# Splitting weights in pieces of 512 columns beside an attention phase

### Which function is being tuned?

```python
x = x + L0_xattn(ctx_1024, ctx_1024, layernorm(x), mask, Wk, bk, Wv, bv, Wq, bq, Wo, bo)   # 16 heads of 16
x = x + L0_ffn(layernorm(x), ...)      # causal attention, then 8 experts, top 2: w1 [8,256,1024], w2 [8,1024,256]
x = x + L1_xattn(layernorm(x), ctx_1024, Wq, ...)                                           # Wq [256,256]
x = x + L1_ffn(layernorm(x), w_gate, w_up, w_down)     # int32 weights, 256 x 768, scaled by 1/127
...
# inside L0_xattn
scores = einsum('bqhd,bkhd->bhqk', qh, kh)
scores = where(mask, scores, -inf)
attn = softmax(scores, axis=-1)
ctx = einsum('bhqk,bkhd->bqhd', attn, vh)
```

### What does the change do?

The units of splitting become smaller, most of them 512 columns wide instead of 2048. By the loops of the diff they are 64 for the experts, 1 for the query weights, and 4 + 4 + 3 for the last layer: 76 where there were 20. Raw and split buffers become eight of each, of 512 columns, in the same memory. Four units are loaded ahead; the others are loaded in 26 groups, two or three in each, and each group stores the units that were fetched two groups before it. GpSimd's steps for a unit stay as they were.

```diff
+SPLITS = 8
...
-        raw_in, pair_out = ([c.sem(f"{n}{p}") for p in range(2)] for n in ("raw_in", "pair_out"))
+        raw_in, pair_out = ([c.sem(f"{n}{p}") for p in range(SPLITS)] for n in ("raw_in", "pair_out"))
         buffers = Arena(spare)
-        raws = [buffers.take([P, 2048]) for _ in range(2)]
-        prepared = [buffers.take([P, 2, 2048], F16) for _ in range(2)]
-        assert len(prep) < G_ALL - 3
+        raws = [buffers.take([P, 512]) for _ in range(SPLITS)]
+        prepared = [buffers.take([P, 2, 512], F16) for _ in range(SPLITS)]
+        span, ahead = G_ALL - 6, 4
+        fetch = {G: range(ahead + (G - 1) * (len(prep) - ahead) // span, ahead + G * (len(prep) - ahead) // span)
+                 for G in range(1, span + 1)}
+        fetch[0] = range(ahead)
...
             def raw_load(i):
                 src, n, dst, scale, integer = prep[i]
-                if i >= 2:
-                    sp.wait_ge(pair_ready, i - 1)
+                if i >= SPLITS:
+                    sp.wait_ge(pair_ready, i - SPLITS + 1)
...
             if not causal:
-                raw_load(0)
-                raw_load(1)
+                for i in fetch[0]:
+                    raw_load(i)
...
                 if not causal:
-                    if 3 <= G < len(prep) + 3:
-                        pair_store(G - 3)
-                    if 2 <= G - 1 < len(prep):
-                        raw_load(G - 1)
+                    for i in fetch.get(G - 2, ()):
+                        pair_store(i)
+                    if G >= 1:
+                        for i in fetch.get(G, ()):
+                            raw_load(i)
...
+    def pieces(src, dst, take, width, scale, integer):
+        src, wide = chunks(src), src.shape[1]
+        for first in range(0, src.shape[1], take):
+            for at in range(0, wide, width):
+                to = first * wide + at
+                prep.append((src[:, first:first + take, at:at + width], take * width,
+                             dst[:, :, to:to + take * width], scale, integer))
+
     for e in range(E_N):
-        prep += [(chunks(a["w1"][e]), 2048, ew[e, 0], WSCALE, False), (chunks(a["w2"][e]), 2048, ew[e, 1], WSCALE, False)]
+        pieces(a["w1"][e], ew[e, 0], 1, 512, WSCALE, False)
+        pieces(a["w2"][e], ew[e, 1], 2, D, WSCALE, False)
     prep.append((chunks(a["wq2"]), DC * D, lw, 16.0, False))
-    prep += [(chunks(a[n]), DC * F2, lf[k], 2.0 ** -14, True) for k, n in enumerate(("gate", "up", "down"))]
+    for k, (n, take, width) in enumerate((("gate", 1, F2 // 2), ("up", 1, F2 // 2), ("down", 2, D))):
+        pieces(a[n], lf[k], take, width, 2.0 ** -14, True)
```

### What does the profiler show before the change?

One profiled execution on the slowest core, in us unless ns is written; L12 is line 12 of the kernel. 1 busy time (PEld: TensorE's weight loads), 2 busy tenths in 40 slices (PEclk: granted clock), 3 DMA queues, 4 the chain that ended last, 5 costly groups with the idle time before them and its releaser, 6 DMA issues. The chain is left out here.

```text
span 1914.5 us, 40038 instructions
## 1 busy us (share of the span) xinstructions
PE 1688.2 (88%) x13793; PEld 1042.8 (54%) x13794; DVE 1259.0 (66%) x2259; ACT 1078.1 (56%) x2084; POOL 581.3 (30%) x486
## 2 busy tenths in 40 slices
PE   7979888999899799999774699999999559999997
PEld 4642222222366344444464588888888435556565
DVE  6768888899376677877387355555555357667763
ACT  5527888888645377777552344444444135655552
POOL 5634699850141033333367100000000233222000
PEclk9988999999999799999896799999999869999999
DMA  7742666630134222110535222111221432222000
GB/s 223 240 152 72 210 213 209 202 114 17 59 99 131 60 57 82 51 50 22 214 117 183 67 60 61 55 58 60 61 55 56 141 111 78 81 75 66 33 12 23
DMA packets 111011, 188.08 MB, mean 98 GB/s; under 512 B 17040, under 2 KB 83616, under 8 KB 107040
## 3 DMA queue, kind: packets, MB, share of 16 engines
q1 hardware_dynamic: 104160, 168.52, 27.2%
q0 software_dynamic: 6144, 16.79, 2.7%
q10 hardware_dynamic: 576, 1.05, 0.1%
HBM read 112.12 MB, written 69.74 MB: 95 GB/s over the span
## 5 line engine op out<-in xcount | busy, mean ns | idle before, releaser
L1173 DVE TENSOR_REDUCE a_nm<-a_psS 128x2 f32<-128x1024 f32 (+1 forms) x384 | 431.5, 1173 | 35.0 <-PE a_psS L1023 26.8
L1153 ACT ACTIVATE a_prob<-a_psE 128x512 f32<-128x512 f32 (+2 forms) x660 | 333.4, 562 | 88.7 <-PE a_psE L1045 88.3
L1023 PE MATMUL a_psS<-wall 49*128 49x512 f16 (+4 forms) x1024 | 277.8, 359 | 28.2 <-DVE a_nm L1173 11.6
L1045 PE MATMUL a_psE<-wall 50*128 50x512 f16 (+3 forms) x1024 | 277.7, 347 | 28.2 <-DMA wall<-a_nrow 15.8
L1765 ACT ACTIVATE rows<-ex_psH,ex_b 128x256 f32<-128x256 f32 x312 | 130.8, 470 | 214.7 <-PE ex_psH L1795 214.7
L1795 PE MATMUL ex_psH<-ex_xT,wall 128*128 128x256 f16 x1872 | 232.4, 274 | 6.2 <-DVE ex_xT L1701 3.4
L1809 PE MATMUL ex_psY<-wall,ex_hl 128*128 x1872 | 229.8, 273 | 0.8 <-DVEq L1712 0.4
L1045 PEld LDWEIGHTS a_psE<-wall 50*128 50x128 f16 x1024 | 74.7, 94 | 244.3 <-ACT a_prob L1153 99.4
L2007 POOL DMA_INDIRECT la_yg<-s_ys,slots x64 | 63.6, 993 | 474.0 <-POOLq L2516 455.5
L1795 PEld LDWEIGHTS ex_psH<-ex_xT,wall 128*128 x1872 | 182.3, 98 | 33.5 <-issue 11.2
L1809 PEld LDWEIGHTS ex_psY<-wall,ex_hl 128*128 128x128 f16 x1872 | 179.9, 98 | 30.8 <-issue 10.3
(11 more groups left out here) (279 smaller groups left out, 2898.8 us busy)
## 6 DMA issues: line engine op xcount, KB each, us to landing
s_qk<-wall SPq DMA_DIRECT2D x32, 512.0 KB, 3.2
wall<-s_qk SPq DMA_DIRECT2D x128, 128.0 KB
xall<-in_w SPq DMA_DIRECT2D x16, 1024.0 KB, 11.7
s_ew<-xall SPq DMA_DIRECT2D x16, 1024.0 KB, 8.8
wall<-s_ew SPq DMA_DIRECT2D x14, 1024.0 KB
rows<-s_xs SPq DMA_DIRECT2D x39, 256.0 KB, 2.6
s_ys<-ex_yo SPq DMA_DIRECT2D x39, 256.0 KB, 2.2
t_xin<-in_x SPq DMA_DIRECT2D x16, 512.0 KB, 3.9
```

What stands on the lines that cost most here:

```text
L1023: last = pe.matmul(psS[:, bank, col:col + n], Q6[s][at:at + SROWS, pr, t * P:(t + 1) * P], K6[s][at:at + SROWS, pr, 0:n], start=True, stop ...
L1045: last = pe.matmul(psE[unit % NE][:, col:col + w], K6[s][at:at + EROWS, pr, t * P:(t + 1) * P], Q6[s][at:at + EROWS, pr, S - w:S], start=T ...
L1153: act.activation(prob_of(unit)[:, 0:w], psE[unit % NE][:, 0:w], ACT.Exp, scale=ESC).then_inc(p_ready, 1)
L1173: dve.tensor_reduce(nm[G % NM_BUF][:, t, :, i], psS[:, at:at + 2, 0:n], axis=AX.X, op=ALU.max, negate=True).then_inc(s_free, 1)
```

### How long did it take before?

| what | value |
|---|---|
| time, median of 3 runs | 1914.79 us (1914.33 to 1921.28) |
| profiled execution: its own time | 1916.31 us |
| profiled execution: span | 1914.5 us |
| mean granted TensorE clock | 0.946 of full speed |
| busy TensorE matmul / DVE / ACT / POOL | 88% / 66% / 56% / 30% of the span |
| weight splitting on GpSimd: first and last start | 152.2 us and 407.3 us |
| largest unit: load, store | 1024 KB, 1024 KB |

### Faster or slower?

Faster: a run takes 0.69% less time than it did.

| what | before | after |
|---|---|---|
| time, median of 5 runs | 1915.1 us (1914.33 to 1921.28) | 1902.78 us (1898.19 to 1903.83) |
| profiled execution: its own time / span | 1916.31 / 1914.5 us | 1898.19 / 1896.4 us |
| third and last row copy of the first attention | 166.14 and 490.58 us | 165.86 and 475.59 us |

The ratio of the times is 0.9931, with a 95% interval of 0.9915 to 0.9948: 12.3 us less by the medians. The profiled execution of the kernel after is the fastest of its five, so its trace shows a larger gain, 18.1 us of span; 15.0 us of it (490.58 - 475.59) are there when the last row copy of the first attention starts.

What follows compares the result with a forecast made beforehand. It took late rows behind SyncE's store and load to pace the first attention during splitting, DVE otherwise. About 15 groups losing 1.28 us make 19 us, 14 expected back: 1901 us, range 1893 to 1914.

Steps and rivals of the forecast that it cites:

- That late rows, and not DVE, set the pace while weights are split, because they stand in one queue behind a store and a load: First attention, 200 to 350 us: row copies 11.86 us apart, 10.58 after splitting; TensorE waits 12.7 us for rows queued behind 1 MB transfers.
- That the transfers leave late because the store first waits for GpSimd, and that ending this wait is part of the gain: SyncE's store and load leave 5.6 us after the preceding rows, as the store waits for GpSimd, 11.3 us per unit.
- That a group's traffic falls from 2 to 1.4 MB and then mostly clears in time: First attention's groups: traffic falls from 2 MB to about 1.4 MB; transfers start earlier and end mostly before the next rows.
- That a piece costs GpSimd 3.26 us, and 2.77 of them with semaphores 9.6 us of a group's 10.58: GpSimd's splitting: 3.26 us per 512-wide piece, some 0.2 us of semaphores each; 9.6 us fits inside 10.58, not by much.
- The sum, about 15 groups that lose 1.28 us each, 19 us to gain at most and 14 expected: First attention: about 15 groups lose 1.28 us each, 19 us in all; 14 expected back, later phases moving with it.
- some rows will still come late: First attention's 26 splitting groups, with smaller packets: some rows still late by a few tenths, so 14 of 19 us return.
- That the time could end on the other side if GpSimd or the transfers were the pace in all 26 groups (1929 us): All 26 groups at GpSimd's 11.1 or the queue's 11.8 us, the latter ending near 1929; slower by over 0.5%: chance 0.06.

### Why was the prediction right, and which step was not?

The main cause of the gain is the volume of weights that SyncE sends ahead of the row transfers of one group. The change moves the same bytes in 26 groups instead of 18, about 1.4 MB per group instead of 2 MB, so that the two small row transfers, which are issued behind them and which TensorE needs for its next product, land in time: 4.5 us after their issue in the median from 200 to 350 us, where it was 6.3. In the traces the first attention lost 17.6 us to late rows before (its time beyond 10.58 us per group) and 2.9 us after. Storing each small piece a second time, which brings the group to 2.1 MB with pieces, buffers and groups as they were, brought the loss to 27.7 us and the kernel to 1926.19 us.

*That late rows, and not DVE, set the pace while weights are split, because they stand in one queue behind a store and a load:* the first half is right. From 200 to 350 us TensorE waited 12.7 us for rows before and 1.0 after. Undisturbed, DVE is the limit: a group holds eight maxima of 1.217 us, 0.424 us and 0.258 us, 10.42 of its 10.58 us. That the rows follow what was sent ahead of them is shown too, but not that the shared queue is the reason. With the rows issued on ScalarE's queue, and the large units as before, TensorE's wait fell to 0.7 us, but mainly because ScalarE's two issues made each group about 1 us longer and TensorE asked for the rows later; they landed 5.8 us after their issue, and the kernel took 1944.29 us. There they were as late (5.4 and 5.9 us) when no weights moved, beside the tiles of queries and keys that SyncE issued at the same time.

*That the transfers leave late because the store first waits for GpSimd, and that ending this wait is part of the gain:* this step failed. With GpSimd's last step left out of the kernel before, the store left at once, 4.1 us after the rows instead of 5.6, and the phase lost 28.1 us, not less than 17.6. How much was sent ahead of the rows counted, not when GpSimd let it go. The forecast came out all the same, because its sum was taken from the measured steps, 11.86 against 10.58 us, and the same change cuts the volume. GpSimd's pace matters in another case: with four small pieces per group, 13.0 us of its work, the phase lost 44.7 us, and 22.9 with GpSimd's last step left out.

*That a group's traffic falls from 2 to 1.4 MB and then mostly clears in time:* right, and this is the mechanism. Size of a piece is not: four small pieces per group, again 2 MB, lost 22.9 us. With large units on a sparser schedule (of every three groups one with a load, one with a load and a store, one with a store) only the rows behind both were late, eight times, and the phase lost 11.0 us; rows behind one transfer of 1 MB were in time. Small pieces let every group carry an even share.

*That a piece costs GpSimd 3.26 us, and 2.77 of them with semaphores 9.6 us of a group's 10.58:* the steps measured 1.489 + 0.610 + 1.159 = 3.26 us, and GpSimd was busy for 127.2 of 150 us, 9.0 us per group of 10.58. Between the three steps of a piece lie another 0.15 us, near the 0.2 that were estimated. It kept up with a little more room than was put down.

*The sum, about 15 groups that lose 1.28 us each, 19 us to gain at most and 14 expected:* the trace has 13 late steps with 17.6 us to gain, 14.7 gained and 2.9 left over in six late groups, as foreseen ("some rows will still come late"). The time, 1902.78 us, lies 1.8 us from the 1901 predicted. Of the profiled execution's 18.1 us, 3.1 came behind the phase, in instructions that the change doesn't touch; other executions of the kernel took up to 5.6 us more than this one, and what differs in them isn't in any trace.

*That the time could end on the other side if GpSimd or the transfers were the pace in all 26 groups (1929 us):* it didn't, but the margin is real. With each piece stored twice, 2.1 MB in each of 26 groups, the transfers were the pace, at 1926.19 us.

Open is in the main why the large units lost more, 28.1 against 17.6 us, when the store didn't wait for GpSimd. A part is TensorE's clock: after groups in which TensorE waited for rows it fell to 1.2 GHz for 3.4 us in four groups, which took 13.25 to 13.83 us, and in one in the kernel before, which took 13.31; the other late groups of the two kernels took 10.8 to 12.7 us. The rows also landed later, 6.0 to 7.6 us after their issue from 200 to 350 us against 4.2 to 6.6. The weight transfers took 11.6 us to land in the median, against 9.2 before, and stood directly behind the loads of queries and keys; whether that order is the reason wasn't tried apart. Open is also what holds the rows behind 2 MB, their place in the queue or the traffic itself.

### What carries over to other kernels?

A small transfer on the critical path can be held up by the bulk traffic sent ahead of it, and what counted here is the bulk ahead of it within its period, not the mean rate and not the size of one transfer. Spread background traffic evenly over the periods, and look for late steps one by one: which group carried what, and which step was late. A wait that shrinks does not show that a transfer lands earlier: compare issue and landing. Moving the small transfer to another engine's queue left it nearly as late here, and an engine that is near its limit pays for the issue.

### What did the runs show of the hardware?

Two transfer issues in ScalarE's order, 0.566 us each, made its groups about 1 us longer, also when no weights moved. Two row transfers of 2 KB landed 2.2 to 3.0 us after their issue in quiet groups of the kernel before, and 5.1 to 6.6 us in the groups that were late. The rate of the DMA engines did not go by the size of a piece: from 200 to 350 us, GB/s over busy share is 175 / 0.58 = 302 in the kernel after, but 206 / 0.64 = 322 and 220 / 0.66 = 333 with small pieces four per group (GpSimd's last step left out) and stored twice; with large units it is 210 / 0.64 = 328 before and 201 / 0.65 = 309 with GpSimd's last step left out.
